# GpSimd's weight splits wait for the norm at the attention-to-feed-forward passage, and the last head norm's steps are reordered

**Profile.** The page is one execution under the profiler, slowest core; times in us unless marked ns, Lnnn a source line. Parts: engine busy times, 40 slices in busy tenths (PEclk is TensorE's granted clock), DMA queues, the critical chain, the costliest instruction groups (busy, mean ns, idle before and its releaser), DMA issues.

```text
span 551.4 us, 8717 instructions; the slowest of 8 cores (541.2 to 551.4 us)
## 1 busy us (share of the span) xinstructions
PE 497.0 (90%) x3478; PEld 446.2 (81%) x3480; DVE 373.9 (68%) x566; ACT 205.4 (37%) x391; POOL 244.8 (44%) x181
## 2 busy tenths in 40 slices
PE   1599999878999999999999689999998788999997
PEld 0598999868888997989998678999985545999996
DVE  5867666856647456767666848469376897579883
ACT  1444454443432322454545453243221632342320
POOL 3622752642265254226726622553332711456651
PEclk9989999978999999999999999999999899899999
DMA  8503304411332011013005244303021020034521
GB/s 228 179 2 96 97 1 122 122 63 33 152 122 96 19 36 42 1 48 113 33 14 216 90 178 154 130 23 133 22 78 38 0 77 2 0 144 202 186 81 39
DMA packets 10344, 47.07 MB, mean 85 GB/s; under 512 B 1728, under 2 KB 2112, under 8 KB 5952
## 3 DMA queue, kind: packets, MB, share of 16 engines
q1 hardware_dynamic: 10016, 46.42, 24.3%
q10 hardware_dynamic: 288, 0.09, 0.1%
HBM read 45.99 MB, written 0.52 MB: 84 GB/s over the span
## 4 chain that ended last, share of the span: by engine, by line
PE 64%; DVE 13%; issue 10%; POOL 9%; ACT 3%; DMA 1%; POOLq 0%; ACTq 0%; DVEq 0%
PE bank L195 19%; PE bank L196 18%; PE bank L197 18%; POOL w_in L1538 2%; DVE x_rows L1066 2%; DVE stats L1053 2%; POOL w_in L1515 2%; POOL ffn_hidden L1515 2%; PE bank L390 2%; PE bank L433 2%; POOL rstd L1524 1%; DVE x_turned L1027 1%; DVE x_turned L1083 1%; POOL y_rstd L1519 1%; PE bank L417 1%
## 5 line engine op out<-in xcount | busy, mean ns | idle before, releaser
L195 PE MATMUL bank<-x_turned,w_in 128*128 128x256 f32 x528 | 154.5, 293 | 7.2 <-DVE x_turned L1027 6.7
L196 PE MATMUL bank<-x_turned,w_in 128*128 128x256 f32 x528 | 152.6, 289 | 0.0
L197 PE MATMUL bank<-x_turned,w_in 128*128 128x256 f32 x528 | 152.4, 289 | 0.0
L195 PEld LDWEIGHTS bank<-x_turned,w_in 128*128 128x128 f32 x528 | 104.6, 198 | 9.2 <-issue 7.1
L196 PEld LDWEIGHTS bank<-x_turned,w_in 128*128 128x128 f32 x528 | 104.6, 198 | 0.8
L197 PEld LDWEIGHTS bank<-x_turned,w_in 128*128 128x128 f32 x528 | 104.5, 198 | 0.0
L1515 POOL TENSOR_TENSOR ffn_hidden<-hidden,one 128x512 fp32r<-128x512 f32 x41 | 49.5, 1213 | 109.0 <-ACT hidden L921 71.3
L1027 DVE TENSOR_TENSOR ffn_hidden<-hidden,ffn_hidden 128x512 fp32r<-128x512 f32 x41 | 55.4, 1362 | 48.9 <-POOL ffn_hidden L1515 48.9
L1538 POOL TENSOR_TENSOR w_in<-raw_in,w_in 128x1024 fp32r<-128x1024 f32 x25 | 64.6, 2583 | 2.0
L195 PE MATMUL bank<-w_out,ffn_hidden 128*128 128x512 f32 x164 | 64.7, 394 | 0.0
L196 PE MATMUL bank<-w_out,ffn_hidden 128*128 128x512 f32 x164 | 64.1, 391 | 0.0
(11 more groups left out here) (201 smaller groups left out, 941.6 us busy)
## 6 DMA issues: line engine op xcount, KB each, us to landing
raw_in<-wa_mlp_dram SPq DMA_DIRECT2D x9, 1024.0 KB, 5.8
raw_in<-wa_attn_dram SPq DMA_DIRECT2D x8, 1024.0 KB, 5.1
raw_in<-wa_ffn_dram SPq DMA_DIRECT2D x8, 1024.0 KB, 7.7
raw_out<-wb_ffn_dram SPq DMA_DIRECT2D x8, 1024.0 KB, 5.2
raw_out<-wb_mlp_dram SPq DMA_DIRECT2D x9, 512.0 KB, 3.5
raw_out<-wb_attn_dram SPq DMA_DIRECT2D x8, 256.0 KB, 2.6
quant_area_attn<-quant_w_dram SPq DMA_DIRECT2D x1, 1024.0 KB, 7.3
quant_area_attn<-x_rows_dram SPq DMA_DIRECT2D x1, 1024.0 KB, 12.3
```

Source lines behind the costliest of these rows:

```text
L195: pe.matmul(out_, wh, vh, start=start, stop=False)
L196: pe.matmul(out_, wh, vl, start=False, stop=False)
L197: return pe.matmul(out_, wl, vh, start=False, stop=stop)
```

**Timings so far.**

- median time: 553.23 us (3 runs, 552.4 to 554.11)
- profiled execution, its own time: 553.21 us
- its span, slowest core (of 541.2 to 551.4 us): 551.4 us
- TensorE matmul busy: 497.0 us, 90%
- VectorE / ScalarE / GpSimd busy: 373.9 / 205.4 / 244.8 us
- TensorE share of the chain that ended last: 64%
- mean granted TensorE clock, core 0: 0.977

**Computes.**

```python
x = x + _L0_attn_ref(_layernorm(x), ...)
# _L0_attn_ref:
for i in range(L):                                   # L = 2
    xn = layer_norm(x, ln_gamma, ln_beta)
    ret = msr(xn, Wq[i], Wk[i], Wv[i], Wg[i], Wo[i], gn_gamma[i], gn_beta[i], D) + x
    rn = layer_norm(ret, ln_gamma, ln_beta)
    ffn = jax.nn.gelu(rn @ W1[i] + b1[i]) @ W2[i] + b2[i]
    x = ffn + ret
# msr: scores = q k^T * D; y = scores v; y = group_norm(y); return silu(x @ Wg) * y @ Wo
```

**Modification.** GpSimd waits for the norm's rows (`ln_rows`) before `split_in_rest` in the last attention item, and for the split of the turned rows (`ln_low`) before the first feed-forward item's `split_in`. The steps of the head norm of item n are moved: on TensorE `sum_turn(n)`, `turn_back(n)` and `attn_out(n)` each come a matmul group earlier; on ScalarE `y_copy(n)` moves into the attention item, `y_square(n)`, `y_affine(n)` and `gated_hi(n)` come one activation earlier and `split_out` one later; on VectorE `y_scale(n)` comes before `split_in`.

```diff
@@ TensorE, ffn_item @@
                     ffn_head(l, i, ft)
+                    if i == 0 and ft == 0:
+                        sum_turn(n)
                     if i == 0 and ft == 1:
                         attn_out(n - 1)
-                        sum_turn(n)
-                    if i == 0 and ft == FT - 1:
+                    if i == 0 and ft == 2:
                         turn_back(n)
-                    if i == 1 and ft == 1:
+                    if i == 1 and ft == 0:
                         attn_out(n)
@@ ScalarE, attn_item @@
                 if i >= 1:
                     y_affine(n - 1)
+                if i == NI - 1:
+                    y_copy(n)
                 if i >= 2:
                     gated_hi(n - 1)
@@ ScalarE, ffn_item @@
                     if i == 0 and ft == 0:
-                        y_copy(n)
+                        y_square(n)
                         split_in(chunk_of(2 * l + 1, SPLIT_IN_AT[i]))
+                    if i == 0 and ft == 1:
                         split_out(chunk_of(2 * l + 1, SPLIT_OUT_FFN[i]))
-                    if i == 0 and ft == 1:
-                        y_square(n)
-                    if i == 0 and ft == FT - 1:
+                    if i == 0 and ft == 2:
                         y_affine(n)
                         gated_hi(n)
@@ VectorE, ffn_item @@
                 if i == 0:
                     y_sum(n)
+                    y_scale(n)
                     split_in(chunk_of(2 * l + 1, SPLIT_IN_AT[i]))
-                    y_scale(n)
@@ GpSimd, attn_item @@
                 if i == NI - 1:
                     norm_pow("ln", 2 * (2 * l + 1) + 1)
+                    pool.wait_ge(s["ln_rows"], 2 * (2 * l + 1) + 2)
                     split_in_rest(chunk_of(2 * l, SPLIT_IN_AT[i]))
                     diag_low(n)
@@ GpSimd, ffn_item @@
             def ffn_item(l, i):
                 m = l * NI + i
+                if i == 0:
+                    pool.wait_ge(s["ln_low"], KT // 2 * (2 * (2 * l + 1) + 1))
                 if i in SPLIT_IN_AT:
                     split_in(chunk_of(2 * l + 1, SPLIT_IN_AT[i]))
```

**Outcome.**

| | before | after |
|---|---|---|
| median time | 552.89 us | 534.43 us |
| span of the slowest core | 551.4 us | 532.4 us |
| spans of all cores | 541.2 to 551.4 us | 530.6 to 532.4 us |
| TensorE matmul busy | 497.0 us, 90% | 490.5 us, 92% |
| mean granted clock, slowest core | 0.977 | 0.993 |

What follows compares the result with a forecast made beforehand. TensorE bounds the span but stops for the norm's chain on VectorE; 8.6 us per passage, two passages making 17 us, gave 553.2 - 17 = 536 us. Predicted 537 us, range 531 to 545 us.

Steps and rivals of the forecast that it cites:

- VectorE's operations stretch beside GpSimd's splits, and the waits undo it: At the attention to feed-forward passage: x_turned subtraction 2.71 us against 0.69 us, x_rows 3.02 us; moving both splits out ends this.
- How much sooner the pair would be ready: Last x_turned pair on VectorE: about 3.2 us sooner, at 113 instead of 117.65 us, when TensorE gets there too.
- The sum of one passage: Attention to feed-forward, one layer: waits and clock won, less new waits and partial clock recovery, 8.6 us.
- 3.4 + 2.1 us of waits: TensorE's waits for x_turned (3.38 us) and, one item on, y_rows (2.06 us), counted as saved in each passage.
- about 1 us for x_rows: TensorE's wait for x_rows at the norm, about 1 us saved per passage, with x_rows about 1.9 us sooner.
- 4.6 us of clock: Work lost per passage to TensorE's low granted clock after the two waits: 0.52 over 6 us, 0.57 over 4 us.
- 0.8 us held back for a slow recovery: Subtracted from each passage's gain for a TensorE clock that recovers only in part: 0.8 us.
- New waits of 1.7 us: Added TensorE waits per passage: about 1 us for y_rows, its y_rstd behind the later split, and 0.7 us for gated rows.
- Two passages make the whole: All layers have the attention to feed-forward passage, so two make 17 us: 553.2 - 17 = 536 us.
- The way to the other side: Late split delays weights or y_rstd; TensorE idles over 5 us next item, clock drops: about 556 us; slower 0.03.
- The clock falls behind TensorE's waits: After the x_turned and y_rows waits TensorE's clock is 0.52 and 0.57; if it stays low, gain nearer 9 us.

**Why the prediction was right.**

The change made the kernel 18.5 us faster, 534.43 us after 552.89 us. The main cause is that GpSimd no longer works beside VectorE while VectorE makes the operands TensorE is about to wait for. The two waits of GpSimd alone gave 540.17 us (13.0 us less than before), the reordering alone 547.56 us (5.6 us less), and the sum is the whole within the noise. That GpSimd's activity itself does it was shown by putting one useless 1.89 us operation back at the old place in the changed kernel: the cast of x_turned went from 0.42 to 1.77 us, TensorE waited 1.3 us for it, and the kernel took 540.28 us.

The prediction was 537 us with a range of 531 to 545 us. Point by point:

- **VectorE's operations stretch beside GpSimd's splits, and the waits undo it.** Right. x_rows went from 3.02 to 1.00 us (foretold 1.9 us sooner), and the last x_turned pair, a cast and a subtraction, from 1.78 + 2.71 us to 0.42 + 0.69 us. The Trainium skill, "SBUF — State Buffer", section "Who interferes with whom", says that VectorE and GpSimd share one pair of SBUF ports under an exclusive lock, and that the first to issue has the pair for its whole instruction while the other one blocks. The traces agree. On the slowest core before, the cast began at 113.13 us and ended at 114.91 us, just after GpSimd's operation had ended (112.65 + 1.98 = 114.63 us); on the core where VectorE began first, GpSimd's took 2.29 us in place of 1.90 us.
- **How much sooner the pair would be ready.** Mis-sized in words: 3.2 us was given, but the times beside it, 113 in place of 117.65 us, already said 4.6 us. Measured from the start of x_rows, the pair's end moved from 11.68 to 7.12 us, 4.56 us sooner. The stretch of the pair alone is 3.4 us (1.78 + 2.71 less 0.42 + 0.69); the other 1.2 us is that the pair also starts sooner when x_rows is short. The sum used the TensorE wait of 3.4 us, so the time did not suffer.
- **The sum of one passage: 3.4 + 2.1 us of waits and about 1 us for x_rows, less 1.7 us of new waits (4.8 us), and 4.6 us of clock less 0.8 us (3.8 us).** Gave 8.6 us; measured 10.25 us in the first passage and 8.9 us in the second. The gain in waits was put too low: TensorE's idle time fell by 5.6 us (6.94 to 1.30 us) and 6.4 us (7.63 to 1.28 us). The clock came out right for the two passages together (7.1 us against 7.6 us), and for neither alone: TensorE's busy time fell by 4.6 us in the first, so the 0.8 us held back for a slow recovery was not needed, and by 2.5 us in the second. The 4.6 us had been read in the first passage and used for both. In the second passage before, the wait of 2.06 us for y_rows was followed by a clock of 1.00 (324 to 332 us). That the total of the second passage, 8.9 us, lies near 8.6 us is in part luck: the clock gave less and the waits gave more.
- **New waits of 1.7 us.** The term that was too large: gated rows cost 0.4 + 0.4 us and the second y_rows nothing, 0.8 us in all. The fear behind it was that GpSimd's y_rstd would queue behind the later split. The split did delay y_rstd, though by the other way round: it stretched VectorE's y_var_eps, the input of y_rstd, which took 0.99 us and ended at 117.77 us, just after the split at 117.75 us. With GpSimd idle (both GpSimd waits without the reordering, and the reordering without them) it takes 0.16 us. So y_rstd came some 0.8 us late, and with the steps of the head norm moved forward TensorE still did not wait for the second y_rows. With turn_back where it was, the 2.1 us wait stayed (both GpSimd waits without the reordering), though GpSimd had been idle for 2.85 us before y_rstd.
- **Two passages make the whole.** Right: 10.25 + 8.9 = 19.1 us against 19.0 us of span.
- **The way to the other side, over 5 us of idle TensorE behind the late split.** Did not come: the longest wait of the passage after is 0.8 us, one that was there before. The 556 us given for it was worked out from no row.
- **The clock falls behind TensorE's waits.** Supported, but not behind every wait. With matmuls of no use put into the two long waits of the kernel before, the granted clock behind them stayed at 1.00, against 0.52 from 118 to 124 us before. The Trainium skill, "TensorE: Matmul & The Clock Gate", section on the HAM clock gate, says that the array's clock is halved when it has not been busy of late; by that rule the traces agree, as the low clock of 0.52 and 0.57 stood behind waits of 3.38 and 2.06 us. The kernel as a whole did not get measurably faster with them (551.19 us, interval of the ratio 0.9954 to 1.0018; in the second passage of its slowest core there was no wait for x_turned to fill, and the fillers held TensorE up), so the clock's share rests on the windows and on the busy times above, not on a time. And the 2.06 us wait was followed by 0.57 in the first passage of the kernel before and by 1.00 in its second.

Still open is what decides whether the clock falls behind a short wait; the runs here show both outcomes for waits of 1.15 and of 2.06 us.

**What to carry to other kernels.**

Where VectorE makes what TensorE will wait for next, look in the timeline for operations far above their shortest time (here 2.71 us against 0.69 us) and at what GpSimd runs beside them; a wait that holds GpSimd's background work back until then cost nothing here, as TensorE never waited for the weights. Ask what each wait moves: with only the first of the two, the next split moved forward and ran beside the last x_turned pair on every core, and 1.8 us was won; with only the second, 8.2 us; with both, 13.0 us. And look at what the delayed work now runs beside (here y_var_eps, 0.99 us in place of 0.16 us). A short stop of TensorE can cost more than its length, as the work behind it may run at half the clock (here 4.6 and 2.5 us of busy time went in the two passages, beside 5.6 and 6.4 us of idle time).

**What the runs showed of the hardware beyond what was expected.**

- The stall is decided by who starts first, and by a margin of tenths of a microsecond. In one execution of the kernel before, the cores where GpSimd's split began before VectorE's last x_turned pair in both passages ended at 550.7 to 551.4 us, and the core that lost least, with its last x_turned pair at 0.42 and 0.69 us in the first passage and 0.42 and 2.27 us in the second, at 541.2 us. With the change all cores lie between 530.6 and 532.4 us.
- The low clock isn't tied to one wait. The 1.15 us wait for x_rows was followed by a clock of 1.00 in the kernel before (core 0, 108 to 114 us), and a wait of nearly the same length by 0.57, 0.57 and 0.62 from 108 to 112 us in three variants (the second GpSimd wait alone, the reordering alone, the two long waits filled).
- The stretch is not gone everywhere: the cast at 109.89 us, beside GpSimd's two short operations, takes 1.03 us with the change.
- Not every VectorE operation is stretched. With the change GpSimd's 2.40 us split from 107.26 us runs beside VectorE's two mask operations and the `attn_work` split, which each read one input from a PSUM bank. They take 0.56, 0.55 and 0.56 us; in the kernel before, with GpSimd idle, they took 0.55, 0.54 and 0.56 us. So that split was moved to a place where it holds up little.
